# Mixture routing and keys/values in a two-layer gated transformer: pad rows cleared by GpSimd, part of the scatters moved to the next stage, context loaded first

**Profiler page.** One profiled execution on the slowest core, in us unless ns is written; L12 is line 12 of the kernel. 1 busy time (PEld: TensorE's weight loads), 2 busy tenths in 40 slices (PEclk: granted clock), 3 DMA queues, 4 the chain that ended last, 5 costly groups with the idle time before them and its releaser, 6 DMA issues. The chain is left out here.

```text
span 2355.5 us, 36749 instructions
## 1 busy us (share of the span) xinstructions
PE 1694.3 (72%) x7734; PEld 861.3 (37%) x7735; DVE 1372.2 (58%) x3153; ACT 809.5 (34%) x1693; POOL 539.6 (23%) x732
## 2 busy tenths in 40 slices
PE   2983057588888736774898989985850899999980
PEld 1452023355555523441233333322450444444430
DVE  4685037677777738875888878762650233333325
ACT  2351013577777723330555555551010011111100
POOL 2077600133320077710011110110015000000005
PEclk9996578899999957786899999997855899999995
DMA  7022543699996497966566666602106612431116
GB/s 181 16 92 103 186 143 146 162 245 257 245 240 173 122 364 252 371 253 111 83 88 88 87 86 86 87 18 65 39 5 261 238 63 93 173 125 45 40 36 205
DMA packets 224539, 334.16 MB, mean 142 GB/s; under 512 B 32496, under 2 KB 164976, under 8 KB 218224
## 3 DMA queue, kind: packets, MB, share of 16 engines
q1 hardware_dynamic: 139408, 179.13, 29.5%
q0 software_dynamic: 52224, 123.77, 19.9%
q10 hardware_dynamic: 32832, 30.42, 3.9%
HBM read 240.82 MB, written 126.22 MB: 156 GB/s over the span
## 5 line engine op out<-in xcount | busy, mean ns | idle before, releaser
L2159 DVE TENSOR_REDUCE xa_top<-xa_bank_u 128x1 f32<-128x512 f32 x512 | 330.5, 687 | 90.0 <-PE xa_bank_u L2002 83.9
L2130 ACT ACTIVATE xa_p<-xa_bank_s 128x1024 f32<-128x1024 f32 x256 | 250.4, 1022 | 251.1 <-PE xa_bank_s L2022 250.8
L2415 PE MATMUL ex_bank_h<-ex_w,ex_xT 128*128 x640 | 282.6, 595 | 0.0
L2002 PE MATMUL xa_bank_u<-xa_ks,xa_qs 96*128 96x512 bf16 x512 | 202.2, 415 | 56.4 <-DMA xa_vs<-value_rows 25.6
L1233 PE MATMUL ex_bank_gu<-wide_gate_up,ex_xT 128*128 x768 | 158.7, 330 | 45.5 <-issue 35.6
L2494 DVE TENSOR_TENSOR ex_glu<-ex_bank_h,ex_bias 128x512 f32<-128x512 f32 x40 | 27.7, 692 | 254.7 <-PE ex_bank_h L2415 254.7
L2415 PEld LDWEIGHTS ex_bank_h<-ex_w,ex_xT 128*128 128x128 f32 x640 | 119.1, 191 | 134.8 <-issue 134.8
L1991 POOL DMA_DIRECT2D attendedT<-xa_attended x128 | 62.1, 486 | 463.6 <-DVE xa_attended L2195 453.6
L2022 PE MATMUL xa_bank_s<-xa_qs,xa_ks 120*128 120x512 bf16 x512 | 157.1, 396 | 1.8 <-DMA xa_qs<-xa_topsT 1.2
L986 POOL DMA_INDIRECT mix_sorted<-rows,kept_mix_place x128 | 128.4, 1003 | 117.9 <-DVE kept_mix_place L874 69.2
L1603 POOL DMA_INDIRECT cq_got<-mix_results,kept_mix_result_place x128 | 141.0, 1102 | 38.9 <-issue 38.9
(11 more groups left out here) (339 smaller groups left out, 2918.0 us busy)
## 6 DMA issues: line engine op xcount, KB each, us to landing
ex_xs<-mix_sorted SPq DMA_DIRECT2D x192, 128.0 KB, 5.7
mix_results<-ex_ys ACTq DMA_DIRECT2D x192, 128.0 KB, 5.4
cq_raw<-in_L_ffn_w_dram SPq DMA_DIRECT2D x24, 1024.0 KB, 11.3
wT<-cq_turned_w SPq DMA_DIRECT2D x24, 1024.0 KB, 13.4
ex_w<-wT POOLq DMA_DIRECT2D x8, 2048.0 KB, 9.0
wide_gate_up<-in_L_ffn_gate_proj_dram POOLq DMA_DIRECT2D x64, 192.0 KB, 5.3
wide_gate_up<-in_L_ffn_up_proj_dram POOLq DMA_DIRECT2D x64, 192.0 KB, 6.1
wide_down<-in_L_ffn_down_proj_dram POOLq DMA_DIRECT2D x64, 192.0 KB, 7.9
```

What stands on the lines that cost most here:

```text
L2002: nc.tensor.matmul(bank_u[u % 2][:, :], qs[0:PART_ROWS, at + j * P:at + (j + 1) * P], ks[0:PART_ROWS, at:at + S], start=True, stop=True).t ...
L2130: nc.scalar.activation(p[half * QUAD + j][:, n * 2 * S:(n + 1) * 2 * S], bank_s[n][:, :], ACT.Exp).then_inc(exp_ready, 1)
L2159: nc.vector.tensor_reduce(top[:, j * HG + h:j * HG + h + 1], bank_u[u % 2][:, :], AX_X, ALU.max).then_inc(unit_used, 1)
L2415: mm = nc.tensor.matmul(bank_h[n % 2][:, half * I1:(half + 1) * I1], xT[n % 2][:, c * P:(c + 1) * P], w1[:, ds(slot * UP + (half * HC + c) ...
```

**Timings so far.**

| what | us |
|---|---|
| median of three runs | 2359.31 |
| the profiled execution | 2357.02 |
| span of its trace | 2355.5 |
| first VectorE statistics of x (set_up) | 25.2 |
| first instructions of attend_and_route | 36.3 |
| first softmax row maximum of batch 0 | 53.3 |
| first product with probabilities of batch 0 | 61.8 |
| first clearing DMA issued | 256.3 |
| TensorE's wait at L1489 for the first `ctx_tile` | 90.4 |
| last VectorE work of keys and values | about 424 |
| first rows fetched for the experts | 427.4 |

**Task.**

```python
x = x + tanh(g_xattn[0]) * L0_xattn(layernorm(x), ctx)
#   q = ctx @ Wq.T + bq; k = ctx @ Wk.T + bk       (both from the context alone)
#   attention = softmax(q @ k.T); result = layernorm(x) @ attention.T   (per batch)
x = x + tanh(g_ffn[0]) * L0_ffn(layernorm(x))
#   router: 64 experts, top 8; rows sorted by expert, bf16
#   silu(rows @ gate_e) * (rows @ up_e) @ down_e, weighted sum of the 8
x = x + tanh(g_xattn[1]) * L1_xattn(layernorm(x), ctx, pos, pos)
#   k, v = split(ctx @ Wkv); axial rotary on q and k; 32 heads of 16
x = x + tanh(g_ffn[1]) * L1_ffn(layernorm(x))      # 8 experts, top 2
```

**Change tried.** The context comes in per batch and ahead of x, in `attend_and_route` instead of `set_up`; the moments of all of x are taken by VectorE after the softmax of batch 0. The expert weights' first loads wait until x, the context and the router are there. Ten tiles (80 indirect DMAs) are scattered inside `attend_and_route` instead of twelve (96); the other six (48 instead of 32) go in the next stage. POOL also clears the 64 pads there, eight addresses read at a time, instead of SyncE and ScalarE. The picks are spread over batches 0 to 2 instead of 2 and 3.

```diff
@@ set_up: loads of x and ctx, and bn_stats/bn_aggr of x, leave it
-            sp.dma_start(k.xres[:, :].rearrange("p (n h) -> p n h", h=H),
-                         k.x.rearrange("b (j p) h -> p (b j) h", p=P)).then_inc(x_loaded, 16)
-            sp.dma_start(k.ctx_rows[:, :].rearrange("p (n c) -> p n c", c=C),
-                         k.ctx.rearrange("b (j p) c -> p (b j) c", p=P)).then_inc(weights_loaded, 16)
...
@@ attend_and_route, sync
             sp.dma_start(wk[:, :], k.L0_Wk).then_inc(w_loaded, 16)
+            for b in range(NB):
+                sp.dma_start(k.ctx_rows[:, b * TB * C:(b + 1) * TB * C].rearrange("p (n c) -> p n c", c=C),
+                             k.ctx[b].rearrange("(j p) c -> p j c", p=P)).then_inc(ctx_loaded[b], 16)
+                if b == 0:
+                    sp.dma_start(k.xres[:, :].rearrange("p (n h) -> p n h", h=H),
+                                 k.x.rearrange("b (j p) h -> p (b j) h", p=P)).then_inc(x_loaded, 16)
...
@@ attend_and_route, gpsimd
+            pool.wait_ge(x_loaded, 16)
+            pool.wait_ge(ctx_loaded[NB - 1], 16)
+            pool.wait_ge(router_loaded, HC * 16)
             for n in range(WIDE_RING):
                 k.wide.load(k, pool, n, n)
...
-                if b + 1 < NB:
-                    scatter_batch(nc, k, mix, b, k.sent)
+                scatter_tiles(nc, k, mix, b * TB, min((b + 1) * TB, EARLY_TILES), k.sent)   # EARLY_TILES = 10
...
@@ attend_and_route, tensor: the router is waited for in batch 1, ctx per batch
-            pe.wait_ge(router_loaded, HC * 16)
             for b in range(NB):
                 first = uses_to(b)
+                pe.wait_ge(ctx_loaded[b], 16)
...
@@ attend_and_route, scalar: the square root of x's variances goes behind batch 0's exponentials
-            norm_scales_scalar(act, nc, k, all_var_ready, all_sqrt_ready)
+            nc.scalar.preload_act_table_set(POWER_SET)
...
+                if b == 0:
+                    norm_scales_scalar(act, nc, k, all_var_ready, all_sqrt_ready)
...
@@ attend_and_route, vector
+            def norm_all_x():
+                dve.wait_ge(x_loaded, 16)
+                for t in range(NT):
+                    need(dve, x_moments_ready, t - TB + 1)
+                    nc.vector.bn_stats(x_stats[:, 6 * (t % TB):6 * (t % TB) + 6], k.xres[:, t * H:(t + 1) * H]).then_inc(x_stats_ready, 1)
+                    if t >= 1:
...
+                        nc.vector.bn_aggr(k.moments[:, 2 * t - 2:2 * t], x_stats[:, 6 * s:6 * s + 6]).then_inc(x_moments_ready, 1)
...
+                norm_scales_vector(dve, nc, k, all_var_ready, all_sqrt_ready, all_scale_step)
...
+                if b == 0:          # behind the probabilities of batch 0
+                    norm_all_x()
+                    norm_batch(0)
...
-def scatter_last_batch(nc, k, mix, block):
+def scatter_last_tiles(nc, k, mix, routed, stack, block):
+    _, _, sem = stage_memory(nc, stack, "sl")
+    pads_cleared = sem("pads_cleared")
+    AT_ONCE = 8
     @block.gpsimd
     def _(pool):
-        scatter_batch(nc, k, mix, NB - 1, k.sent)
+        scatter_tiles(nc, k, mix, EARLY_TILES, NT, k.sent)
+        for e in range(0, mix.experts, AT_ONCE):
+            pads = known_values(nc, mybir.EngineType.Pool, routed.pad_at[0:1, ds(e, AT_ONCE)], mix.blank - P)
+            for at in pads:
+                pool.dma_start(mix.sorted[ds(at, P), :], routed.zeros[:, :]).then_inc(pads_cleared, 16)
         pool.wait_ge(k.sent, NT * mix.chosen * 16)
+        pool.wait_ge(pads_cleared, mix.experts * 16)
...
@@ context_keys_values, vector
             keys.rotate(nc, k, dve, b)
+            if b < 3:
+                places.pick(nc, dve, 6 * b, 2)
             keys.split(nc, dve, b)
-            if b == 2:
-                places.pick(nc, dve, 0, 2 * TB)
-            elif b == 3:
-                places.pick(nc, dve, 2 * TB, 2 * TB)
+            if b < 3:
+                places.pick(nc, dve, 6 * b + 2, 4 if b < 2 else 2)
...
@@ flamingo_layers
-                    finish_route(nc, k, k.mix0, "fr0", routed, stage, block)
-                    scatter_last_batch(nc, k, k.mix0, block)
+                    scatter_last_tiles(nc, k, k.mix0, routed, stage, block)
```

More of the change, by code:

```diff
@@ L42 @@
 RANKS = 2048
+EARLY_TILES = 10
 spent = []
@@ L113, in set_up @@
         gate_raw = sb("gate_raw", [P, 4], F32)
-        stats = sb("stats", [P, NT * 6], F32)
-        x_loaded = sem("x_loaded")
         gates_loaded = sem("gates_loaded")
@@ L119, in set_up @@
         const_cut = sem("const_cut")
-        stats_ready = sem("stats_ready")
-        moments_ready = sem("moments_ready")
         gates_ready = sem("gates_ready")
@@ L135, in _ @@
             sp.wait_ge(gates_loaded, 32)
-            sp.wait_ge(weights_loaded, 48)
+            sp.wait_ge(weights_loaded, 32)
         @block.gpsimd
@@ L163, in _ @@
             nc.scalar.activation(k.gates[:, :], gate_raw[:, :], ACT.Tanh).then_inc(gates_ready, 1)
[L165 to L172, removed]
 class Mixture:
@@ L541, in attend_and_route @@
         stats = sb("stats", [P, TB * 6], F32)
+        x_stats = stats
         moments = sb("moments", [P, TB * 2], F32)
@@ L579, in attend_and_route @@
         w_loaded, router_loaded = sem("w_loaded"), sem("router_loaded")
+        x_loaded, ctx_loaded = sem("x_loaded"), [sem(f"ctx_loaded{b}") for b in range(NB)]
+        x_stats_ready, x_moments_ready = sem("x_stats_ready"), sem("x_moments_ready")
         all_var_ready, all_sqrt_ready, all_scale_step = sem("all_var_ready"), sem("all_sqrt_ready"), sem("all_scale_step")
@@ L666, in route_rows @@
                 turn_row(0)
+                if b == 1:
+                    pe.wait_ge(router_loaded, HC * 16)
                 for j in range(TB):
@@ L795, in _ @@
         def _(dve):
-            norm_scales_vector(dve, nc, k, all_var_ready, all_sqrt_ready, all_scale_step)
             nc.vector.tensor_scalar(region_at[:, :], k.iota[0:1, 0:E], float(mix.region), None, ALU.mult).then_inc(region_step, 1)
@@ L875, in make_places, with norm_batch @@
                                                ALU.mult, ALU.add).then_inc(place_ready, 1)
-            dve.wait_ge(cleared, 1)
-            dve.sem_inc(before_added, 1)
-            for b in range(NB):
+            def norm_all_x():
[4 more added lines that the diff above has]
+                    if t >= 1:
+                        dve.wait_ge(x_stats_ready, t)
+                        s = (t - 1) % TB
+                        nc.vector.bn_aggr(k.moments[:, 2 * t - 2:2 * t], x_stats[:, 6 * s:6 * s + 6]).then_inc(x_moments_ready, 1)
+                dve.wait_ge(x_stats_ready, NT)
+                nc.vector.bn_aggr(k.moments[:, 2 * NT - 2:2 * NT], x_stats[:, 6 * (TB - 1):6 * TB]).then_inc(x_moments_ready, 1)
+                dve.wait_ge(x_moments_ready, NT)
+                norm_scales_vector(dve, nc, k, all_var_ready, all_sqrt_ready, all_scale_step)
+            def norm_batch(b):
                 need(dve, bank_a_made, normed_use(b - 1, HC) if b else 0)
@@ L886, in _ @@
                                             ALU.subtract, ALU.mult).then_inc(normed_ready, 1)
+            dve.wait_ge(cleared, 1)
+            dve.sem_inc(before_added, 1)
+            for b in range(NB):
+                if b >= 1:
+                    norm_batch(b)
                 if b >= 1:
@@ L977, in _, with scatter_tiles @@
             nc.vector.tensor_tensor(mix.rows_at[:, :], unused[:, :], bank_d[0:1, 0:NBK], ALU.add).then_inc(table_step, 1)
-def scatter_batch(nc, k, mix, b, sent):
+def scatter_tiles(nc, k, mix, first, end, sent):
     K = mix.chosen
-    for t in range(b * TB, (b + 1) * TB):
+    for t in range(first, end):
         for c in range(K):
```

**Estimate beforehand.** Between first attention and experts, waiting rather than arithmetic was taken to bound the kernel. POOL's chain ending at 360 us instead of 424 gains 64 us, the start no more than 2 us: 2295 us, between 2274 and 2322 us.

**After the run.** New time over old: 0.9655, so faster.

The kernel after takes 2275.16 us at the median (2268.86 to 2280.51, four runs) against 2357.20 us for the kernel before in the same comparison (2350.97 to 2359.49, four runs). The ratio is 0.9655, with a 95% interval of 0.9616 to 0.9694, so 82 us are gone. The profiled execution took 2268.86 us with a span of 2267.4 us.

What follows compares the result with a forecast made beforehand.

Steps and rivals of the forecast that it cites:

- The clearing bounds the keys and values: Stage after routing: pad clearing on SyncE delays the weight load; without it keys and values start 73 us earlier.
- the first part: Kernel start: x's statistics move behind the softmax, context chain starts some 20 us earlier; no more than 2 us gained.
- The picks fit into VectorE's idle time, and the keys and values shrink from 108 to 92 us: Keys and values: VectorE idles 36 of 100 us, most picks fit there; work takes about 92 us, ending near 336 us.
- POOL becomes the longer chain: Keys and values stage: POOL's 48 scatters take 60 us, to about 297 us, then 64 clearings; stage ends at 360 us.
- A clearing on POOL costs 0.9 us: POOL after its scatters: an addressed clearing estimated at 0.9 us against 0.61 us for a plain transfer, 58 us in all.
- 5 us for landing and the end of the stage: Behind POOL's 64 clearings: 5 us added for landing and the end, giving 360 us instead of 424.

**Why the kernel became faster, and where the prediction was off.**

The cause of the gain is an order of instructions. In the kernel before, SyncE and ScalarE first cleared 64 pads, for 53 us, and only then did SyncE issue the load of the key and value weights and ScalarE copy the context that TensorE waited for; TensorE stood still for 90 us at that wait, 28 of them before the stage began, while POOL issued nothing after its scatters. With the clearing on POOL, the load is issued as soon as the stage begins. With that alone done in the kernel before, the time fell from 2360.5 us to 2309.6 us, by 51 us, and the experts started 47.9 us earlier; with that alone undone in the changed kernel, the time rose from 2275.2 us, measured in another comparison, to 2326.0 us, also by 51 us, and the experts started 46.5 us later. No run left the clearing on SyncE and ScalarE behind the load and the copies, so the 51 us are the worth of taking it out of their way and do not show that it has to be POOL that clears. The remaining 31 us belong to the other parts and the spread of the later stages. At the start of the experts, by one run each, ten early tiles instead of twelve are worth 14.5 us, the context first 9.2 us (5 to 9 us by batch 0's first product with probabilities), the spread picks 1.7 us at most.

Step by step, as the prediction had it:

- **The clearing bounds the keys and values.** Right. It put their start 73 us earlier; the trace shows 83.5 us (317.6 to 234.1 us). The 10 us more are a term that was too small: the stage was to begin 19 us earlier, near 237 us, and began at about 228 us. Sixteen scatters at 1.26 us are 20 us, and the rest came from the first part, which was counted with 2 us and measured 5 to 9 us.
- **The picks fit into VectorE's idle time, and the keys and values shrink from 108 to 92 us.** This step failed. From the first key product to VectorE's last work it was 106.3 us and is 100.3 us. The idle time was real, 36 us of 100, but 22 us of it were VectorE's waits for TensorE, whose first products of the four batches came every 24 us (at 317.6, 341.6, 365.5 and 389.4 us). Work put into such waits shortened only the tail behind the last of these products: with the picks spread but the pads on SyncE and ScalarE that tail fell from 34.6 to 22.8 us, the three batches before it grew from 71.7 to 73.2 us, and the same chain took 96.1 us, 10 us less. With the pads on POOL it takes 100.3 us; their traffic now lies beside the stores of keys and values, and ScalarE waited 9.8 us for SyncE's stores instead of 2.8 us. The saving did not reach the end of the stage either: in the kernel after with the picks put back behind the last two batches VectorE ended 8.9 us later and the experts started 1.7 us later.
- **POOL becomes the longer chain.** Right, and shown by that same run with the picks put back: delaying VectorE's end by 8.9 us hardly moved the next stage. In the kernel after, SyncE too has done its work at 340.7 us and then waits 4.9 us for the end of the stage.
- **A clearing on POOL costs 0.9 us.** Too high. It costs 0.54 us of POOL's time, and 0.66 us with the gaps in which eight addresses are read; 42 us for all 64 instead of 58 us. With the earlier start of the stage, POOL's last clearing was over at 332.7 us instead of 355 us.
- **5 us for landing and the end of the stage.** Too low, as a cost was missing. From the end of POOL's last clearing to the experts' first fetch it is 16.8 us: 3.3 us until POOL's wait for the last pads is over (336.0 us), 9.2 us for the DRAIN that closes POOL's program for the stage (336.2 to 345.4 us), and about 4 us in which the engines meet and the next stage starts, about as much as behind VectorE before. The forecast had no DRAIN.

The two errors in POOL's chain partly cancel, which is luck: its last clearing was put 22 us too late, and what follows it 12 us too short, which leaves 10 us. Another 3.5 us were lost by setting POOL's end against VectorE's last work at 424 us instead of the experts' first fetch at 427.4 us. So the gain up to the experts was forecast at 64 us and is 77.9 us in the traces, which is 14 of the 20 us between the forecast of 2295 us and the measured 2275 us. The rest lies in the stages behind, which do the same work in all these kernels and took 1916 to 1933 us. The median is only 1 us inside the range of 2274 to 2322 us, and two of the four runs (2268.9 and 2269.9 us) are below it.

These lines of the waits, first of the kernel before and then of the one after (engine, line, what it waited for: us in total, times, longest), show both halves, the wait that went and the one that grew:

```profile
PE kv_rp_bank L1489 <- ACT kv_ctx_tile L1855: 106.0, 4, 90.4
...
ACT kv_values L1859 <- SPq L1809: 2.8, 1, 2.8
```
```profile
PE kv_rp_bank L1518 <- ACT kv_ctx_tile L1884: 30.1, 4, 11.8
...
ACT kv_values L1888 <- SPq L1838: 9.8, 2, 8.4
```

In the kernel after, POOL's last clearing ends at 332.7 us in the rows, and POOL's DMA queue moves data until about 336 us. The Trainium skill, "Perfetto Trace Analysis", section "DMA Instruction — SWDGE (GPSIMD)", says that the end which the profiler reports for a transfer issued by GpSimd is the end of descriptor generation, not of the movement of data; the trace agrees, with 3 us of POOL's own traffic behind that end. The Trainium skill, "DMA: Bandwidth & Descriptors", section "SWDGE vs HWDGE vs iDMA", gives plain transfers to SyncE and ScalarE. Here the opposite made the kernel 51 us faster, because these plain transfers stood ahead of a load and of copies that others waited for; the measurement decides.

**What to carry to other kernels.**

Look at what stands behind a long run of transfers in the program of the engine that issues them: a load that others wait for comes first, and work that only has to be done by the end of the stage goes last or to an engine that nobody waits for. Before idle time is filled, ask what ends each piece of it: idle time that ends in a wait for the bounding engine can hide work but shortens only the tail. And cost the end of a stage by the engine that will now be last, not by the one that was last before, with what that engine still works behind its last transfer.

**What the runs showed of the hardware.**

POOL's DMAs cost time once more at the end of a stage. POOL's program for the stage closes with an instruction that the trace names DRAIN. These are its lines (duration in ns, start in us) in the kernel before (32 scatters on POOL in this stage), in the kernel after with the pads given back to SyncE and ScalarE (48 scatters), in the kernel before with only the pads moved (32 scatters, 64 clearings) and in the kernel after (48 and 64):

```profile
L2622 POOLq DRAIN  x1: 2667/2667/2667, 297.8 to 297.8; - x1
L2645 POOLq DRAIN  x1: 3973/3973/3973, 292.0 to 292.0; - x1
L2631 POOLq DRAIN  x1: 7902/7902/7902, 345.1 to 345.1; - x1
L2651 POOLq DRAIN  x1: 9209/9209/9209, 336.2 to 336.2; - x1
```

For 32, 48, 96 and 112 DMAs that is 0.082 to 0.083 us for each of them, so the 64 clearings add 5.2 us. In the kernel after it begins once POOL's wait for its own DMAs is over (336.0 us). What it does no run took apart, nor whether its length goes by DMAs or by their rows, since each of them moves 128 rows.

It costs something only where POOL is last. Then the next stage's first fetch came 13.5 us after the end of POOL's wait for its DMAs (336.0 to 349.5 us in the kernel after, 337.7 to 351.2 us with the picks put back). With VectorE last it came 3.5 us (before) and 4.1 us (pads moved alone) after VectorE's last instruction; with SyncE's store last, 4 to 5 us after the last traffic. POOL is last at the end of the routing stage too, where its DRAIN ended at 254.9 us before the change and at 227.5 us after it; between its scatters it stood idle for 10.3 and 9.5 us there.

From 290 to 333 us the scatters' end, the pads and the stores together moved 319 GB/s at a DMA share of 0.96, so 64 clearings of 128 KB beside the keys and values fill the DMA engines. A clearing took 4.3 us to land there, against 1.8 us where SyncE issued it in the kernel before.
